# Moving the sums and products of an expert routing from VectorE to GpSimd

## The chip, the core and the metric

The kernel runs on one core of a Trainium2 chip. Its engines are named as in the profile: PE is TensorE (matrix products), DVE is VectorE, ACT is ScalarE, POOL is GpSimd, SP is the engine that here only issues transfers. The metric is the device time of one execution in microseconds (us), the median of several runs.

## The reference

The input is 2 sequences of 1024 tokens with 128 features. The output is `x + attention(layernorm(x)) + moe(layernorm(x))`.

- Attention: 16 heads of 8 features, keys and values from a shared projection `c_kv`, a rotary part of 32 features common to all heads, a causal mask, softmax, output product.
- Mixture of experts: `gout = xn @ Wg.T` gives 8 logits a token; the two largest are chosen, and a softmax over them gives two weights. Each expert computes `silu(x W1 + b1) * (x W2 + b2)` with 256 hidden features, and `W3`, `b3` behind it. The output of a token is the weighted sum over its two experts.

Only the bookkeeping between the two lines above is touched: which row of a buffer each token goes to, which expert each slot of that buffer belongs to, and the biases of that expert.

## The kernel before, in words

**Slots.** The tokens are sorted by expert into a buffer `xbuf` in HBM of 24 slots of 256 rows; an expert has as many whole slots as it needs. `rows_i` says for each token and each of its two choices the row it goes to. `etab` says for each slot the offset of its expert's weights, and `b1_t`, `b2_t` hold the slot's biases. The tables have 26 columns (24 slots and 2 more).

**Columns.** The attention runs over 8 groups of 4 heads (4 groups for a sequence), and a group over 12 columns, so that the program has a counter `n` from 0 to 95. In a column PE makes scores of 128 keys against up to 512 queries for 4 heads (L1032), ACT makes the exponentials (`probs`, L732), POOL sets the part above the diagonal to zero in the diagonal columns (`affine_select`, L613), and PE multiplies with the values two columns later (L981). Columns 0 to 3 and 8 to 11 of a group are diagonal, 4 to 7 are not. PE waits for the mask (`mask_done`) before that product; its instructions run in program order. `probs` has three buffers.

**Ring.** Between those, each column holds items of a ring: products whose row maxima DVE takes for the group after (`max1`, L891 to L894 and L1327; `max2`, L901, L903 and L1332), transposes of results (`oT`, L914 and L1343, L1347), the counting products of the routing (`count`, L932 to L939 and L1350, L1351), and from column 29 on the transposes of the expert inputs (`turn`, L948, copied by ACT at L690). The order is made once by `schedule()`; an item's PSUM bank is free when DVE or ACT has taken the item two places before.

**Routing.** DVE does it in pieces behind the ring's items of given columns (`routing(n)`, L1253): the choice of the two experts in column 4, the rows (`route_rows`) in column 7, the table (`route_table`) in column 12, the bias tables in columns 14 and 16, the weights in column 18. `step` counts an instruction on the semaphore `dve_chain`, and `settle` waits for all of them.

**POOL.** It masks, and from column 10 to column 25 it issues two scatters a column (`scatter`, L591: an indirect transfer of 128 token rows to `xbuf`), 32 in all. The first waits for `rows_ready`. From column 48 on it issues gathers of the results (L602).

**Experts.** SP waits for all scatters (`scattered`) before it loads the first four slots (`load_slot`, L480), and PE's first `turn` waits for that. SP's transfers are issued in program order too: the stores and loads of the maxima (L471, L476), the loads of the next group (L448 to L466) and the slots. At column 48 the experts run (L831 to L841), and they wait for `table_ready`.

## Time and profile before

| | us |
|---|---|
| median of 3 runs | 443.54 (442.21 to 445.09) |
| the profiled execution | 444.41 |
| its span | 442.6 |
| busy: PE / DVE / ACT / POOL | 378.4 / 285.2 / 242.3 / 121.2 |

Over the whole span POOL is busy 27% and DVE 64%. These shares are means over stages that differ much: in the page's table of 40 slices POOL's row has 8, 8, 6, 8 and 5 tenths in the five slices from 111 to 166 us, and 0, 0 and 1 in the three before them. An indirect transfer counts as POOL's busy time here, since POOL writes its descriptors. A row of a timeline gives the start, the time taken, the engine, the line, the operation, its output and inputs and, in brackets, how long the engine was idle before it and what ended that.

### The profile page before, as it was taken

What the parts mean: (1) busy time and instruction counts of PE and PEld (TensorE: products, weight loads), DVE (VectorE), ACT (ScalarE), POOL (GpSimd) and SP (SyncE); (2) the same over time, 40 slices, a digit from 0 to 9 for tenths busy, and PEclk for the clock granted to TensorE, in tenths of its full rate; (3) what the DMA queues carried; (4) which work ended last, traced back from release to release, by engine and by line L of the source; (5) the groups of instructions that cost most, each with busy time, mean ns of one, the idle gap of its engine ahead of it and who ended that gap; (6) DMA issues with size and microseconds to landing.
All of it is one profiled execution on the core that took longest, in us unless ns stands there. A gap on an engine that the chain in (4) does not pass through costs nothing.

```text
span 442.6 us, 8971 instructions
## 1 busy us (share of the span) xinstructions
PE 378.4 (85%) x3272; PEld 201.4 (46%) x3273; DVE 285.2 (64%) x597; ACT 242.3 (55%) x426; POOL 121.2 (27%) x149
## 2 busy tenths in 40 slices
PE   0998676868889989993998999989999999988886
PEld 0478232323433433441447888855534334333334
DVE  4786787878898777671664555564679878881010
ACT  1356092426656556772776344363666665767840
POOL 1100362001886850220020000017036537412020
PEclk9999769869999999996899999999999999999995
DMA  8959253710371183267110111229204801101000
GB/s 290 368 215 178 47 112 70 162 22 1 75 183 47 52 187 90 60 136 107 49 47 1 47 47 47 64 81 190 39 7 94 149 17 28 39 2 49 1 25 24
DMA packets 35995, 38.21 MB, mean 86 GB/s; under 512 B 3408, under 2 KB 27608, under 8 KB 35320
## 3 DMA queue, kind: packets, MB, share of 16 engines
q1 hardware_dynamic: 33608, 32.84, 30.8%
q0 software_dynamic: 2048, 4.20, 3.9%
q10 hardware_dynamic: 304, 0.70, 0.4%
q8 instruction: 23, 0.38, 0.4%
q14 instruction: 12, 0.10, 0.1%
HBM read 13.48 MB, written 11.67 MB: 57 GB/s over the span
## 4 chain that ended last, share of the span: by engine, by line
PE 58%; DVE 12%; DMA 9%; issue 8%; POOL 6%; SPq 3%; ACT 3%; DVEq 0%; POOLq 0%; ACTq 0%
PE ps L981 12%; PE ps L1032 9%; PE ps L891 5%; POOL xbuf L591 5%; PE ps L841 5%; DVE maxima L1332 4%; DVE maxima L1327 4%; PE ps L901 3%; PE ps L831 3%; PE ps L832 2%; PE ps L833 2%; PE ps L892 2%; DMA xin<-xbuf 2%; PE ps L958 2%; PE ps L956 2%
## 5 line engine op out<-in xcount | busy, mean ns | idle before, releaser
L732 ACT ACTIVATE probs<-ps 128x512 f32<-128x512 f32 (+1 forms) x304 | 166.4, 577 | 109.4 <-PE ps L1032 104.9
L1327 DVE TENSOR_REDUCE maxima<-ps 128x1 f32<-128x1024 f32 (+3 forms) x128 | 128.8, 1022 | 47.6 <-PE ps L894 46.1
L613 POOL TENSOR_SCALAR_AFFINE_SELECT probs<-probs 128x512 f32<-128x512 f32 x64 | 41.1, 643 | 240.2 <-ACT probs L732 237.3
L981 PE MATMUL ps<-probs,v_aug 128*9 128x256 f32 (+2 forms) x1280 | 90.8, 364 | 5.3 <-ACT o_sb L702 2.5
L1032 PE MATMUL ps<-stack_b 122*128 122x512 f16 (+3 forms) x288 | 79.8, 331 | 0.3 <-ACT probs L732 0.2
L1332 DVE TENSOR_REDUCE maxima<-ps 128x2 f32<-128x256 f32 (+1 forms) x64 | 50.8, 822 | 15.8 <-PE ps L903 15.5
L891 PE MATMUL ps<-stack_b 120*128 120x512 f16 x96 | 37.7, 392 | 10.2 <-DVE maxima L1327 9.8
L981 PEld LDWEIGHTS ps<-probs,v_aug 128*9 128x9 f32 x1280 | 20.7, 88 | 44.9 <-issue 24.0
L675 ACT ACTIVATE silu<-ps,b_e,scales 128x256 f32<-128x256 f32 x48 | 24.5, 560 | 29.7 <-PE ps L833 29.7
L1279 DVE SCALAR_TENSOR_TENSOR hid<-ps,b_t,silu 128x256 f32<-128x256 f32 x48 | 21.0, 480 | 28.8 <-PE ps L841 24.3
L1032 PEld LDWEIGHTS ps<-stack_b 122*128 122x128 f16 x288 | 24.7, 98 | 23.1 <-issue 8.1
L602 POOL DMA_INDIRECT y_in<-ybuf,rows_i x32 | 32.3, 1009 | 8.1 <-issue 6.4
L591 POOL DMA_INDIRECT xbuf<-x_rows,rows_i x32 | 31.9, 995 | 8.2 <-issue 8.2
L901 PE MATMUL ps<-stack_b 120*128 120x128 f16 (+3 forms) x96 | 24.9, 314 | 6.1 <-DVE maxima L1332 3.5
L831 PE MATMUL ps<-xs,w_hi 128*128 (+1 forms) x96 | 26.3, 274 | 3.9 <-issue 2.5
L1032 PE MATMUL ps<-stack_a 122*128 122x512 f16 (+3 forms) x96 | 28.1, 336 | 1.2 <-ACT probs L732 0.6
L894 PE MATMUL ps<-causal,identb 128*128 128x128 bf16 x128 | 29.1, 227 | 0.0
L892 PE MATMUL ps<-stack_b 120*128 120x512 f16 (+1 forms) x96 | 29.1, 303 | 0.0
L903 PE MATMUL ps<-causal,identb 128*128 128x128 bf16 x128 | 27.3, 232 | 0.0
L832 PE MATMUL ps<-xs,w_hi 128*128 (+1 forms) x96 | 26.2, 273 | 0.0
L833 PE MATMUL ps<-xs,w_lo 128*128 (+1 forms) x96 | 26.2, 273 | 0.0
L841 PE MATMUL ps<-w_sb,hid 128*128 x192 | 25.6, 276 | 0.6 <-DVE xs L1286 0.5
(163 smaller groups left out, 464.9 us busy)
## 6 DMA issues: line engine op xcount, KB each, us to landing
stack_b<-rope_s SPq DMA_DIRECT2D x12, 512.0 KB
xbuf<-zeros SPq DMA_DIRECT2D x1, 3072.0 KB, 21.2
stack_b<-rope_s SPq DMA_DIRECT2D x12, 256.0 KB
xin<-xbuf SPq DMA_DIRECT2D x24, 128.0 KB, 2.4
ybuf<-xs SPq DMA_DIRECT2D x6, 512.0 KB, 3.2
raw<-w SPq DMA_DIRECT2D x2, 1024.0 KB, 8.9
qkbuf<-planes SPq DMA_DIRECT2D x2, 1024.0 KB, 5.4
stack_a<-rope_s SPq DMA_DIRECT2D x6, 256.0 KB, 6.3
```

Source lines behind the costliest of these rows:

```text
L591: pool.indirect_dma_start(xbuf, bass.IndirectOffsetOnAxis(rows_i[:, k * NT + t:k * NT + t + 1], 0), x_rows[:, t, :], None, bounds_check=SL ...
L613: pool.affine_select(out=p, in_=p, compare_op=ALU.is_ge, fill=0.0, base=0, pattern=[[0, G4], [1, PART]], channel_multiplier=-1).then_inc(m ...
L732: act.activation(probs[:, n % 3, j0:j0 + heads, at:BANK], bank(sbank[u], 0, heads * width).rearrange("p (j n) -> p j n", j=heads), ACT.Exp ...
L831: pe.matmul(dst, hi, x_hi, start=True, stop=False)
L841: mm = pe.matmul(bank(4 + k, h * D, (h + 1) * D), hid[:, k, j, h * PART:(h + 1) * PART], parts[j], start=(j == 0), stop=(j == FJ - 1))
L891: pe.matmul(bank(b0), q, stack(slot, (0, QK_ROWS), 1, 0, BANK), start=True, stop=True)
L892: pe.matmul(bank(b0 + 1, 0, end - BANK), q, stack(slot, (0, QK_ROWS), 1, BANK, end), start=True, stop=False)
L901: pe.matmul(bank(b0 + k, 0, end), stack(slot, (0, QK_ROWS), 0, i * PART, end), stack(slot, (0, QK_ROWS), 1, 0, end), start=True, stop=False)
L981: mm = pe.matmul(bank(7, a, z, p0=32 * j, p1=32 * j + HD + 1), v_aug[:, tile, G4 * (g % GPB) + j, :], probs[:, n % 3, j, a:z], start=(kt = ...
L1032: mm = pe.matmul(bank(sbank[u], (j - j0) * width, (j - j0 + 1) * width), stack(slot, (0, ALL_ROWS), 1, kt * PART, (kt + 1) * PART), stack( ...
L1327: ins = dve.tensor_reduce(maxima[:, g % 2, j, i:i + 1], ps[:, b0 * BANK:b0 * BANK + (i + 1) * PART], AX.X, ALU.max)
L1332: ins = dve.tensor_reduce(maxima[:, g % 2, j:j + 2, i], pair[:, :, 0:(i + 1) * PART], AX.X, ALU.max)
```

## The change

The sums and products of three routing pieces go to POOL; comparisons and choices stay on DVE.

- `route_rows` is in POOL's program at column 7, before that column's work. DVE's three comparisons (`route_compare`) come in column 6 and signal `over_ready`.
- `route_table` is at column 13 on POOL. DVE compares at column 12 (`route_ends`, which waits for `rows_ready`) and makes the one-hot table at column 15 (`route_experts`, which waits for `expert_ready`, the clamped expert).
- Both `route_biases` are at column 16 on POOL, before that column's scatters.
- A sum over the 8 experts was one `tensor_reduce` on DVE. On POOL it is `add_up`: three additions of halves, 4, 2 and 1 wide, each waiting for the one before.
- `scalar_tensor_tensor` of the positions becomes a product (`skip`) and an addition.
- `table_ready` is signalled by POOL's last instruction, and DVE too waits for it before the experts.

```diff
+            def add_up(out, part):
+                for half in (E // 2, E // 4):
+                    step(pool.tensor_tensor(part(0, half), part(0, half), part(half, 2 * half), ALU.add))
+                    settle()
+                return pool.tensor_tensor(out, part(0, 1), part(1, 2), ALU.add)
+
+            def route_rows():
+                slots_of, end, start, skip = (per_e[:, i] for i in (1, 2, 3, 5))
+                pool.wait_ge(over_ready, 1)
+                step(add_up(slots_of.unsqueeze(2), lambda a, z: small[:, 0, :, a:z]))
...
+                step(pool.tensor_tensor(small[:, 0], small[:, 1], along(slots_of, E), ALU.mult))
...
+                step(add_up(end.unsqueeze(2), lambda a, z: small[:, 0, :, a:z]))
...
+                step(pool.tensor_tensor(start, end, slots_of, ALU.subtract))
...
+                step(pool.tensor_scalar(skip, start, float(SLOT), None, ALU.mult))
...
+                step(pool.tensor_tensor(pos[:, :, :], pos[:, :, :], along(skip, NT), ALU.add))
...
+                for n in range(TOPK):
+                    step(pool.tensor_tensor(picked[:, n], eq[:, n], pos[:, :, :], ALU.mult))
...
+                pool.tensor_copy(rows_i[:, :], rows_f.rearrange("p k t -> p (k t)")).then_inc(rows_ready, 1)
+
+            def route_table():
+                pool.wait_ge(ends_ready, 1)
+                step(add_up(slot_f[:, 0].unsqueeze(2), lambda a, z: slot_e[:, 0, :, a:z]))
+                settle()
+                pool.tensor_scalar(slot_f[:, 1], slot_f[:, 0], float(E - 1), None, ALU.min).then_inc(expert_ready, 1)
+                pool.wait_ge(expert_ready, 1)
+                step(pool.tensor_scalar(etab[:, :], slot_f[:, 1], float(FF), None, ALU.mult))
+
+            def route_biases(biases, table):
+                for j in range(FJ):
+                    step(pool.tensor_tensor(slot_e[:, 0], slot_e[:, 1],
+                                            along(biases.rearrange("p (e j) -> p j e", j=FJ)[:, j], TAB), ALU.mult))
+                    settle()
+                    last = add_up(table[:, j].unsqueeze(2), lambda a, z: slot_e[:, 0, :, a:z])
...
             for n in range(NG * NCOL):
                 c, kt, at, diagonal = columns(0)[n % NCOL]
+                if n == 7:
+                    route_rows()
+                if n == 13:
+                    route_table()
+                if n == 16:
+                    pool.wait_ge(onehot_ready, 1)
+                    route_biases(w("b1"), b1_t)
+                    pool.wait_ge(b2_scaled, 1)
+                    route_biases(b2_s[:, :], b2_t)
...
+            def route_compare():
+                total, limit = per_e[:, 0], per_e[:, 4]
                 step(dve.tensor_scalar(limit, iota[:, 0:E], float(SLOT), None, ALU.mult))
                 step(dve.tensor_tensor(small[:, 1], along(iota[:, 0:E], E), across(iota[:, 0:E], E), ALU.is_le))
                 settle()
...
+                dve.tensor_tensor(small[:, 0], across(total, E), along(limit, E), ALU.is_gt).then_inc(over_ready, 1)
+
+            def route_ends():
+                dve.wait_ge(rows_ready, 1)
+                dve.tensor_tensor(slot_e[:, 0], along(per_e[:, 2], TAB), across(iota[:, 0:TAB], E), ALU.is_le
+                                  ).then_inc(ends_ready, 1)
+
+            def route_experts():
+                dve.wait_ge(expert_ready, 1)
+                dve.tensor_tensor(slot_e[:, 1], along(iota[:, 0:E], TAB), across(slot_f[:, 1], E), ALU.is_equal
+                                  ).then_inc(onehot_ready, 1)
...
-                elif n == 7:
-                    route_rows()
+                elif n == 6:
+                    route_compare()
                 elif n == 12:
-                    route_table()
-                elif n == 14:
-                    route_biases(w("b1"), b1_t)
-                elif n == 16:
-                    route_biases(b2_s[:, :], b2_t)
-                    dve.sem_inc(table_ready, 1)
+                    route_ends()
+                elif n == 15:
+                    route_experts()
```

What the change does to the order of instructions is best seen on POOL. Before, the program of POOL from column 10 to column 19 (masks L613, scatters L591; a row with x2 stands for two alike):

```order
L613 AFFINE_SELECT probs<-probs 128x4x128 [waits exp_done] x7
L591 DMA xbuf<-x_rows,rows_i 6144x256 [waits rows_split,rows_ready,filled]
L591 DMA xbuf<-x_rows,rows_i 6144x256
L613 AFFINE_SELECT probs<-probs 128x4x128 [waits exp_done]
L591 DMA xbuf<-x_rows,rows_i 6144x256 x2
...
L591 DMA xbuf<-x_rows,rows_i 6144x256 x10
L613 AFFINE_SELECT probs<-probs 128x4x128 [waits exp_done]
```

Behind the mask of column 15 ten scatters follow each other: two of column 15 and eight of columns 16 to 19. In the change, POOL at columns 13 and 16 (its mask is now L699, its scatter L605):

```order
L605 DMA xbuf<-x_rows,rows_i 6144x256 x2
L635 TENSOR_TENSOR slot_e<-slot_e 128x26x4 [waits ends_ready]
L635 TENSOR_TENSOR slot_e<-slot_e 128x26x2 [waits pool_route]
L637 TENSOR_TENSOR slot_f<-slot_e 128x26 [waits pool_route]
L668 TENSOR_SCALAR slot_f<-slot_f 128x26 [waits pool_route]
L670 TENSOR_SCALAR etab<-slot_f 128x26 [waits expert_ready]
L699 AFFINE_SELECT probs<-probs 128x4x128 [waits exp_done]
...
L675 TENSOR_TENSOR slot_e<-slot_e,pack 128x208 [waits onehot_ready]
L635 TENSOR_TENSOR slot_e<-slot_e 128x26x4 [waits pool_route]
L635 TENSOR_TENSOR slot_e<-slot_e 128x26x2 [waits pool_route]
L637 TENSOR_TENSOR b_t<-slot_e 128x26 [waits pool_route]
...
L605 DMA xbuf<-x_rows,rows_i 6144x256 x8
```

Five instructions stand between the scatters of column 12 and the mask of column 13, and sixteen (the last four rows of names four times) between the scatters of column 15 and the eight of columns 16 to 19. The sixteen of `route_rows` stand before the mask of column 8, where POOL had only masks.

On DVE the same stretch, before, from the attn product of column 6 (L1347) to the maxima of column 7 and later:

```order
L1347 TENSOR_TENSOR attn<-ps,rden 128x4x32 [waits dve_chain]
L1327 TENSOR_REDUCE maxima<-ps 128x1 [waits ring_ready] x2
L1192 TENSOR_SCALAR per_e<-pack 128x8
L1193 TENSOR_TENSOR small<-pack 128x64
L1196 TENSOR_TENSOR small<-per_e 128x64 [waits dve_chain]
L1198 TENSOR_REDUCE per_e<-small 128x8 [waits dve_chain]
L1200 TENSOR_TENSOR small<-small,per_e 128x64 [waits dve_chain]
...
L1214 CAST rows_i<-rows_f 128x32 [waits dve_chain]
L1327 TENSOR_REDUCE maxima<-ps 128x1 [waits ring_ready] x6
```

And in the change, with one instruction left at column 12 and one at column 15:

```order
L1392 TENSOR_TENSOR attn<-ps,rden 128x4x32 [waits dve_chain]
L1268 TENSOR_SCALAR per_e<-pack 128x8
L1269 TENSOR_TENSOR small<-pack 128x64
L1271 TENSOR_TENSOR small<-per_e 128x64 [waits dve_chain]
L1372 TENSOR_REDUCE maxima<-ps 128x1 [waits ring_ready] x8
...
L1276 TENSOR_TENSOR slot_e<-per_e,pack 128x208 [waits rows_ready]
...
L1282 TENSOR_TENSOR slot_e<-pack,slot_f 128x208 [waits expert_ready]
```

The eight maxima now follow each other without the rows between them, and the two waits are new.

## Rows read from the trace of the kernel before

**Rows 1.** The page, part 4: the chain that ended last, by engine.
```profile
PE 58%; DVE 12%; DMA 9%; issue 8%; POOL 6%; SPq 3%; ACT 3%; DVEq 0%; POOLq 0%; ACTq 0%
```
**Rows 2.** The chain from 98 to 172 us: start, us, what.
```profile
159.95 7.52 DMA xbuf<-x_rows,rows_i
167.49 2.95 DMA xin<-xbuf
...
170.57 0.62 PE ps L948 x8
```
**Rows 3.** Timeline of POOL: the masks of columns 8, 10, 20, and 26 with 27.
```profile
105.29 0.64 POOL L613 TENSOR_SCALAR_AFFINE_SELECT probs<-probs 128x512 f32<-128x512 f32 x1 [32.50 <-ACT probs L732]
...
111.29 0.64 POOL L613 TENSOR_SCALAR_AFFINE_SELECT probs<-probs 128x512 f32<-128x512 f32 x1 [1.39 <-ACT probs L732]
...
142.39 0.63 POOL L613 TENSOR_SCALAR_AFFINE_SELECT probs<-probs 128x512 f32<-128x512 f32 x1 [1.54 <-ACT probs L732]
...
160.93 1.24 POOL L613 TENSOR_SCALAR_AFFINE_SELECT probs<-probs 128x512 f32<-128x512 f32 x2
```
**Rows 4.** POOL's groups: busy us, mean ns of one, idle before.
```profile
L613 POOL TENSOR_SCALAR_AFFINE_SELECT probs<-probs 128x512 f32<-128x512 f32 x64 | 41.1, 643 | 240.2 <-ACT probs L732 237.3 <-DVEq L1317 2.7
...
L591 POOL DMA_INDIRECT xbuf<-x_rows,rows_i x32 | 31.9, 995 | 8.2 <-issue 8.2
L577 POOL TENSOR_TENSOR w_lo<-raw,w_hi 128x1024 f16<-128x1024 f32 x4 | 8.4, 2125 | 6.1 <-ACT raw L710 6.1
L570 POOL TENSOR_TENSOR x_rows<-xn,x_rows 128x2048 f16<-128x2048 f32 x1 | 4.0, 4050 | 7.1 <-issue 7.1
...
L552 POOL PARTITION_ALL_REDUCE amax_all<-amax x1 | 0.4, 388 | 18.0 <-DVE amax L1089 18.0
...
L1438 POOL MEMSET const-float32-0.0<- 128x1 f32 x1 | 0.1, 100 | 0.3 <-issue 0.3
```
**Rows 5.** Timeline of PE: products that waited, and those with masks 8 and 20.
```profile
107.03 0.39 PE L891 MATMUL ps<-stack_b 120*128 120x512 f16 x1 [1.12 <-DVE maxima L1327]
...
109.26 0.62 PE L981 MATMUL ps<-probs,v_aug 128*9 128x256 f32 x8
...
145.06 0.62 PE L981 MATMUL ps<-probs,v_aug 128*9 128x256 f32 x8
...
161.73 0.41 PE L981 MATMUL ps<-probs,v_aug 128*9 128x128 f32 x8 [1.44 <-POOL probs L613]
...
207.44 1.01 PE L948 MATMUL ps<-identh,xin 128*128 128x128 f16 x8 [6.81 <-DMA xin<-xbuf]
```
**Rows 6.** Timeline of DVE around the rows, and at column 15.
```profile
99.32 0.29 DVE L1347 TENSOR_TENSOR attn<-ps,rden 128x128 f32<-128x128 f32 x1
...
103.07 0.16 DVE L1192 TENSOR_SCALAR per_e<-pack 128x8 f32<-128x8 f32 x1
...
105.93 0.18 DVE L1214 CAST rows_i<-rows_f 128x32 uint32<-128x32 f32 x1
...
125.66 2.22 DVE L1327 TENSOR_REDUCE maxima<-ps 128x1 f32<-128x1024 f32 x2
```
**Rows 7.** Waits from 110 to 172 us: us in total, times, longest.
```profile
PE ps L891 <- DVE maxima L1327: 2.4, 4, 1.2
...
PE ps L901 <- DVE maxima L1332: 2.0, 3, 1.5
```
**Rows 8.** Timeline of POOL at the start: dependent instructions.
```profile
1.48 0.30 POOL L544 TENSOR_SCALAR_AFFINE_SELECT identf<-identf 128x128 f32<-128x128 f32 x1 [0.35 <-POOL causal L542]
1.84 0.29 POOL L547 CAST identh<-identf 128x128 f16<-128x128 f32 x1
```
**Rows 9.** Timeline of SP's transfers.
```profile
188.23 0.32 SPq L471 DMA_DIRECT2D maxbuf<-max_t  x1
...
200.17 1.91 SPq L480 DMA_DIRECT2D xin<-xbuf  x4
```
**Rows 10.** Busy time of each engine, granted clock, DMA share, GB/s.
```profile
208.00:212.50 4.50, 4.50 (x26) 1.91 (x24) 1.30 (x2) 2.65 (x5) 0.00 (x0) 0.50 0.22 64
```

More of the change, by code:

```diff
@@ L384, in build @@
         table_ready = sem("table_ready")
+        pool_route = sem("pool_route")
+        b2_scaled = sem("b2_scaled")
+        over_ready, ends_ready, expert_ready, onehot_ready = (
+            sem(n) for n in ("over_ready", "ends_ready", "expert_ready", "onehot_ready"))
         zeros_ready = sem("zeros_ready")
@@ L605, in gather, with step, settle @@
                                         ).then_inc(gathered[m % YIN], 16)
+            routed = [0]
+            def step(ins):
+                routed[0] += 1
+                return ins.then_inc(pool_route, 1)
+            def settle():
+                pool.wait_ge(pool_route, routed[0])
+            def add_up(out, part):
[3 more added lines that the diff above has]
+                return pool.tensor_tensor(out, part(0, 1), part(1, 2), ALU.add)
@@ new lines, in route_table @@
+            def route_table():
+                pool.wait_ge(ends_ready, 1)
+                step(add_up(slot_f[:, 0].unsqueeze(2), lambda a, z: slot_e[:, 0, :, a:z]))
+                settle()
+                pool.tensor_scalar(slot_f[:, 1], slot_f[:, 0], float(E - 1), None, ALU.min).then_inc(expert_ready, 1)
[5 more added lines that the diff above has]
+                                            along(biases.rearrange("p (e j) -> p j e", j=FJ)[:, j], TAB), ALU.mult))
+                    settle()
+                    last = add_up(table[:, j].unsqueeze(2), lambda a, z: slot_e[:, 0, :, a:z])
+                    if table is b1_t or j < FJ - 1:
+                        step(last)
+                        settle()
+                    else:
+                        last.then_inc(table_ready, 1)
@@ L1187, in route_choices @@
                 dve.tensor_tensor(sel[:, :, :], eq[:, 0], eq[:, 1], ALU.add).then_inc(sel_ready, 1)
-            def route_rows():
-                total, slots_of, end, start, limit = (per_e[:, i] for i in range(5))
+            def route_compare():
+                total, limit = per_e[:, 0], per_e[:, 4]
                 step(dve.tensor_scalar(limit, iota[:, 0:E], float(SLOT), None, ALU.mult))
@@ L1194, in route_rows @@
                 settle()
-                step(dve.tensor_tensor(small[:, 0], across(total, E), along(limit, E), ALU.is_gt))
-                settle()
-                step(dve.tensor_reduce(slots_of, small[:, 0], AX.X, ALU.add))
-                settle()
-                step(dve.tensor_tensor(small[:, 0], small[:, 1], along(slots_of, E), ALU.mult))
-                settle()
-                step(dve.tensor_reduce(end, small[:, 0], AX.X, ALU.add))
-                settle()
-                step(dve.tensor_tensor(start, end, slots_of, ALU.subtract))
@@ L1205, in route_rows @@
-                settle()
-                step(dve.scalar_tensor_tensor(out=pos[:, :, :], in0=along(start, NT), scalar=float(SLOT),
-                                              in1=pos[:, :, :], op0=ALU.mult, op1=ALU.add))
-                settle()
-                for n in range(TOPK):
-                    step(dve.tensor_tensor(picked[:, n], eq[:, n], pos[:, :, :], ALU.mult))
-                settle()
-                step(dve.tensor_reduce(rows_f[:, :, :], picked[:, :, :, :], AX.X, ALU.add))
@@ L1229, in route_biases @@
-            def route_biases(biases, table):
-                for j in range(FJ):
-                    step(dve.tensor_tensor(slot_e[:, 0], slot_e[:, 1],
-                                           along(biases.rearrange("p (e j) -> p j e", j=FJ)[:, j], TAB), ALU.mult))
-                    settle()
-                    step(dve.tensor_reduce(table[:, j], slot_e[:, 0], AX.X, ALU.add))
-                    settle()
+                dve.tensor_tensor(small[:, 0], across(total, E), along(limit, E), ALU.is_gt).then_inc(over_ready, 1)
@@ L1289, in experts @@
                 dve.sem_inc(y_done, 2)
+                dve.wait_ge(table_ready, 1)
                 for k in range(2):
```

33 lines of the change are left out of this document (14 added, 19 removed).

## The prediction

> **What bounds the kernel now.** I read the views from coarse to fine. The page's chain of what ended last comes first: TensorE holds 58% of it, and POOL 6%, about 27 us [rows 1]. A share of POOL in that chain is the thing to explain, because POOL is the engine that gets work here. The reader should next look at the same chain between 98 and 172 us: its last links there are the last scatter with its landing (7.52 us), the load of the first expert inputs (2.95 us), and the transposes that TensorE can start only then [rows 2]. The timeline of POOL shows what stands ahead of that last scatter. From the mask of column 10 at 111.29 us to the masks of columns 26 and 27 at 160.93 us it works through 32 scatters and 14 masks, and waits for another engine in one place: 1.54 us before the mask of column 20 at 142.39 us [rows 3]. A scatter takes 995 ns and some 0.25 us of issue around it (8.2 us over 32) [rows 4]. From column 20 on a column costs POOL (160.93 - 142.39) / 6 = 3.09 us [rows 3], and TensorE waits on it: 1.44 us for a mask at 161.73 us [rows 5]. So in this stretch the order is: exponentials of a column, its mask and two scatters on POOL, then the product with the values on TensorE two columns later.
>
> DVE is the other party. Its routing stands at 103.07 to 106.11 us (rows of the slots) [rows 6], the table and the biases behind it; TensorE waits 1.12 us for a maximum behind the first piece [rows 5], and 2.4 + 2.0 us for maxima between 110 and 172 us [rows 7].
>
> **The change, part by part.**
>
> *Rows of the slots (column 7).* DVE loses nine of its twelve instructions there, 3.04 us from start to end less the 0.6 us of the three comparisons, which now stand behind the attn product at 99.32 us, where DVE had nothing to do [rows 6]. What comes back is at most the 1.12 us that TensorE waits at 107.03 us. Behind it the mask of column 10 starts at about 110.2 instead of 111.29 us. I take **-1.1 us** on the start of POOL's chain.
>
> POOL gets 16 instructions for it. No instruction as small as these with two inputs is in the trace, so the price is an estimate: the two-input ones take 2125 ns for 1024 columns and 4050 ns for 2048 [rows 4], which is 1.88 ns a column and 0.20 us fixed. An instruction that waits for the one before starts 0.06 us after its end (1.48 + 0.30, then 1.84) [rows 8]. For widths of 32, 16, 8, 64, 32, 16, 8, 8, 8, three times 128, again 128, 64, 32 and the cast that makes 4.7 us, and 0.9 us of handing over: 5.6 us. They start when the comparisons are done, near 100.3 us, and end near 105.9 us. POOL is idle there for 32.5 us before the mask of column 8 at 105.29 us [rows 3]; that mask moves to 105.9 us, and TensorE asks for it at 109.26 us [rows 5]. So they cost **nothing**, and the cover is 109.26 - 105.9 - 0.64, some 2.7 us. If it were gone, this would be added in full at the start of the chain.
>
> *Table of experts (column 13).* Five instructions on POOL ahead of the mask of column 13, behind six scatters: widths of 104, 52, 26 and twice 26: 0.40 + 0.30 + 0.25 + 0.20 + 0.20, and 5 x 0.06: **+1.65 us**, all of it between scatters that have no gap. DVE keeps its comparison (column 12) and its one-hot (column 15), whose wait should be over: POOL clamps the expert near 121 us, and DVE comes there between the two maxima at 125.66 us [rows 6].
>
> *Bias tables (column 16).* Sixteen instructions on POOL, ahead of eight scatters: four times a product of 208 and sums of 104, 52, 26: 0.59 + 0.40 + 0.30 + 0.25 = 1.54 us, times 4 is 6.16 us, and 16 x 0.06: **+7.1 us**. DVE loses eight instructions there. TensorE will gain some of its 4.4 us of waits [rows 7], but only to stand longer later: it used the mask of column 20 at 145.06 us [rows 5], will ask for it some 2 us earlier, and POOL is not ready.
>
> *Sum on the chain.* Before, POOL is free at 142.39 - 1.54 = 140.85 us. Now 140.85 - 1.1 + 1.65 + 7.1 = 148.5 us, so the mask of column 20 starts **6.1 us** later than before. The idle 1.54 us is what the slack pays of the 8.75 us. From there POOL goes on at 3.09 us a column with no further slack, the last scatter and its landing move by the same, and so do the input load and the transposes, where TensorE has only 0.52 us of waiting to give. Behind them nothing has a time of its own: the loads that TensorE waits for at 207.44 us (6.81 us) [rows 5] are issued by SP at 200.17 us, in order behind a store of maxima at 188.23 us [rows 9], and that one hangs on DVE and TensorE.
>
> *A cost that is hidden.* TensorE will stand still for about 6 us before the product of column 20 (ready near 143 us, mask near 149.2 us). After its 6.81 us of standing at 207 us the granted clock was 0.50, the lower level (1.2 GHz), for the next 4.5 us, with TensorE busy all of it [rows 10]. At that level it does half the work, so 2 to 2.5 us are lost. I count nothing: TensorE's waits for POOL behind column 20 (1.44 us in one row) and POOL's 3.09 us a column cover it, and in full it would add up to 1 us.
>
> *Bounds of the price.* The cheapest instruction of POOL is a memset of one column, 0.10 us [rows 4]; with 0.06 us between, the 21 instructions on the chain cost 3.4 us, and the delay is 3.4 - 1.1 - 1.54 = 0.8 us. The dearest small one is the reduction over partitions, 0.39 us [rows 4], and the longest handing over 0.35 us [rows 8]: 21 x 0.74 = 15.5 us, a delay of 12.9 us, and the 16 instructions of the rows would then end at 112.1 us and eat their cover, 2 to 3 us more. I stay with the line through the two-input rows, since these are the same operation on the same engine.
>
> *A rule against it.* The arrays are read as 26 rows of 4, 2 and 1 columns. The trace has a product-like instruction that reads 16 separate rows of 128 (4050 ns for 2048 columns), and it is no dearer by the column than the one with 1024 in a piece (2125 ns) [rows 4]: breaks between rows cost nothing that shows. The Trainium skill, GPSIMD Engine Reference, section Performance pitfalls for Q7 kernels, says that every small read command costs about 102 cycles that do not overlap with the one before, unless one access pattern takes them all. With one command a row, and 52 row reads in a sum of 26 rows, an estimate by that page (85 ns at 1.2 GHz) is 4.4 us an instruction, and the sum would end beyond 500 us; with one command an instruction it says what I took.
>
> **Profile against runs.** The profiled execution took 444.4 us (span 442.6 us), the median of three runs is 443.5 us, 0.9 us less. So the profile of the change should show 450.5 us, and its median about **449.7 us**. I take 1%, some 4.4 us, as what a measurement of this kernel tells from no change: 439.1 to 448.0 us is the same.
>
> **Rivals.**
> - *Forecast*: the delay is 4 to 9.5 us, 447.5 to 453 us. Chance 0.57.
> - *POOL's small instructions are cheap*, 0.16 to 0.3 us each with their handing over: delay 0.8 to 3.7 us, 444.3 to 447.3 us. For it: the memset. Against it: that one reads nothing. Chance 0.15, all of it within 1%.
> - *The delay is given back* where TensorE waits 6.81 us for its input loads at 207 us. It would take away 4 us or more, if SP had issued those loads at a fixed time; 443.5 to 446 us. Against it stands SP's order, above. Chance 0.06, within 1%.
> - *Faster: DVE is the bound from column 6 to 18.* The mechanism is DVE's queue of maxima: the place is 103 to 133 us, the price TensorE's 1.12 + 2.4 + 2.0 = 5.5 us of waits for maxima, which gives 438 us. It decides if POOL's 21 instructions take less than its 1.54 us of idle time and what the earlier start gives, 2.6 us together, and if POOL has slack in its 3.09 us a column, which the rows do not show. Chance 0.06. The Trainium skill, Perfetto Trace Analysis, section Optimizing Scalar/DVE Operations, holds that moving work from a saturated DVE to another engine, even this one, may pay; the trace agrees that DVE holds TensorE up there, and disagrees on POOL being free.
> - *POOL's small instructions are dear*, 0.5 to 0.74 us each: delay 9.5 to 16 us, 453 to 460 us; DVE would then also wait for the clamped expert at column 15. Chance 0.13.
> - *Each row of an access pattern costs time.* From the rows: a mask with 4 rows of 128 takes 643 ns, one with a single row 0.30 us [rows 4, 8], so a row could cost at most 0.114 us; the 15 sums of 26 rows on the chain would cost some 40 us more: 490 us. The 16-row instruction speaks against it, which would leave 2.2 us for 2048 columns. The rule above is this rival's. Chance 0.03.
>
> **The numbers.** Likeliest 449.7 us. The range leaves out the faster case, the cheapest part of the second, the upper half of the dear one and the last: 445 to 456 us. Faster 0.06; same 0.15 + 0.06 and a little of the forecast's lower edge, 0.22; slower 0.72.
>
> **What would show it.** In the profile of the change: the mask of column 8 still before 109 us; the scatters of column 16 start some 10 us after the mask of column 15; the mask of column 20 at 148 to 149 us without idle time before it; one wait of TensorE for a mask of 5 to 7 us near 143 to 149 us, with a lower granted clock behind it; the last scatter near 166 us; DVE with no wait at its one-hot. The sizes of the sums of 26 rows, 0.25 to 0.4 us, settle which of the price rivals holds. I am wrong if the mask of column 20 has idle time before it, or if the last scatter is late and the end is not.

## The result, and the profile after

The change makes the kernel slower. Its median is **450.99 us** (4 runs, 449.34 to 451.98), beside 443.81 us for the kernel before in as many runs taken beside it: ratio **1.0119** (95% interval 1.0074 to 1.0165). This ratio, to which the interval belongs, is not the quotient of the two medians, which is 1.016. The prediction was 449.7 us, in a range of 445 to 456, that is 1.4% above the 443.54 us that it started from. The profiled execution took 451.40 us with a span of 449.6 us, 6.99 us more than before.

From the page: the busy time of each engine, and the engines' shares of the chain that ended last.

```profile
PE 378.9 (84%) x3272; PEld 200.8 (45%) x3273; DVE 279.7 (62%) x577; ACT 241.9 (54%) x426; POOL 133.4 (30%) x186
...
PE 61%; DVE 12%; issue 7%; DMA 6%; POOL 5%; SPq 4%; ACT 3%; DVEq 0%; POOLq 0%; ACTq 0%
```

POOL is busy 30% of the time and 5% of the chain. Neither number shows what happened. The timeline of POOL does, as before in [rows 3] (start in us, busy us, engine, line; in brackets the idle time before the row and what ended it):

```profile
101.59 0.55 POOL L635 TENSOR_TENSOR small<-small 128x32 f32<-128x32 f32 x2 [27.40 <-DVE small L1271]
...
107.16 0.21 POOL L661 CAST rows_i<-rows_f 128x32 uint32<-128x32 f32 x1
107.33 0.64 POOL L699 TENSOR_SCALAR_AFFINE_SELECT probs<-probs 128x512 f32<-128x512 f32 x1
111.44 0.64 POOL L699 TENSOR_SCALAR_AFFINE_SELECT probs<-probs 128x512 f32<-128x512 f32 x1 [1.39 <-ACT probs L818]
121.23 0.81 POOL L635 TENSOR_TENSOR slot_e<-slot_e 128x104 f32<-128x104 f32 x2
...
122.83 0.32 POOL L670 TENSOR_SCALAR etab<-slot_f 128x26 int32<-128x26 f32 x1
123.09 0.63 POOL L699 TENSOR_SCALAR_AFFINE_SELECT probs<-probs 128x512 f32<-128x512 f32 x1
...
132.45 0.65 POOL L675 TENSOR_TENSOR slot_e<-slot_e,pack 128x208 f32<-128x208 f32 x1
...
139.77 0.23 POOL L637 TENSOR_TENSOR b_t<-slot_e 128x26 f32<-128x26 f32 x1
140.48 1.01 POOL L605 DMA_INDIRECT xbuf<-x_rows,rows_i  x1 [0.47 <-issue]
...
150.42 0.66 POOL L699 TENSOR_SCALAR_AFFINE_SELECT probs<-probs 128x512 f32<-128x512 f32 x1
...
168.00 0.97 POOL L605 DMA_INDIRECT xbuf<-x_rows,rows_i  x1 [0.30 <-issue]
168.97 1.24 POOL L699 TENSOR_SCALAR_AFFINE_SELECT probs<-probs 128x512 f32<-128x512 f32 x2
```

The three pieces measure 107.37 - 101.59 = 5.8 us (rows), 1.86 us (table, to the mask of column 13) and 140.00 - 132.45 = 7.55 us (biases). The mask of column 20 starts at 150.42 us where it was 142.39 us, and the 1.54 us of idle time before it are gone: the row has no bracket. From there POOL goes on at 3.09 us a column as before, (168.97 - 150.42) / 6, up to the last scatter at 168.00 us.

Of the 8.03 us by which mask 20 is later, 1.41 us are not the change's. The whole run is later by 1.4 us already at 67 us (mask of column 0 at 68.41 us, against 67.00 before), ahead of the first of the moved instructions. Over all runs below this start lies anywhere from 66.2 to 69.4 us, whatever the edit, so from here on places are given from the mask of column 0. Mask 20 then moved by **6.6 us**, and so did the masks of columns 26 and 27.

TensorE in the same stretch, against [rows 5]:

```profile
107.18 0.38 PE L977 MATMUL ps<-stack_b 120*128 120x512 f16 x1
...
123.87 0.84 PE L1067 MATMUL ps<-probs,v_aug 128*9 128x256 f32 x16 [1.78 <-POOL probs L699]
...
127.05 0.41 PE L1067 MATMUL ps<-probs,v_aug 128*9 128x128 f32 x8 [1.53 <-POOL probs L699]
...
151.23 1.04 PE L1067 MATMUL ps<-probs,v_aug 128*9 128x256 f32 x8 [5.81 <-POOL probs L699]
...
216.40 1.01 PE L1034 MATMUL ps<-identh,xin 128*128 128x128 f16 x8 [7.26 <-DMA xin<-xbuf]
```

The wait of 1.12 us at 107 us has gone. In its place stand 1.78 us for mask 13 (behind the table), 1.53 us for mask 14 and 5.81 us for mask 20. The first two are not in the prediction. The wait for the input loads, 6.81 us before at 207 us, is now 7.26 us: nothing was given back there.

The same as sums: TensorE's waits from 100 to 250 us (us in total, times, longest), first of the kernel before:

```profile
PE ps L891 <- DVE maxima L1327: 3.5, 5, 1.2
PE ps L981 <- POOL probs L613: 2.1, 3, 1.4
```

and of the change:

```profile
PE ps L1067 <- POOL probs L699: 10.7, 5, 5.8
...
PE ps L977 <- DVE maxima L1372: 1.1, 3, 0.4
```

Waits for DVE's maxima went from 3.5 to 1.1 us in this row, waits for POOL's masks from 2.1 to 10.7 us. DVE was relieved, and TensorE waits longer, for another engine. Nothing shows that POOL and DVE slow each other in their work: over the whole run the maxima (L1327, now L1372) take 1022 ns on average in both profiles, and the masks 643 and 641 ns.

Last, the windows of the new wait and behind it (busy us and count of PE, PEld, DVE, ACT, POOL, then granted clock, DMA share, GB/s):

```profile
145.00:151.20 6.20, 0.41 (x4) 0.13 (x3) 1.12 (x2) 0.88 (x2) 4.86 (x6) 0.88 0.16 53
151.20:158.00 6.80, 6.77 (x60) 2.61 (x61) 3.30 (x5) 1.74 (x3) 5.79 (x7) 0.61 0.13 41
158.00:166.00 8.00, 7.75 (x72) 3.76 (x69) 6.58 (x10) 5.17 (x11) 6.74 (x9) 1.00 0.50 110
```

TensorE was busy 0.41 of 6.2 us, and then worked at a mean granted clock of 0.61 of 2.4 GHz, nearer to the lower level (1.2 GHz) than to the upper. POOL meanwhile was busy 5.79 of 6.8 us, with masks and scatters at its own pace.

### The profile page after: what moved, and what is told of

It is laid out like the page before. It is cut to its first block, busy times and chain, and to the rows that moved or that the text cites. A ratio compares the mean times of both kernels' runs of the same rounds, so it can differ in the third digit from the quotient of the medians.

```text
span 449.6 us, 8986 instructions
## 1 busy us (share of the span) xinstructions
PE 378.9 (84%) x3272; PEld 200.8 (45%) x3273; DVE 279.7 (62%) x577; ACT 241.9 (54%) x426; POOL 133.4 (30%) x186
## 3 DMA queue, kind: packets, MB, share of 16 engines
q0 software_dynamic: 2048, 4.20, 3.9%
## 4 chain that ended last, share of the span: by engine, by line
PE 61%; DVE 12%; issue 7%; DMA 6%; POOL 5%; SPq 4%; ACT 3%; DVEq 0%; POOLq 0%; ACTq 0%
PE ps L1067 14%; PE ps L1118 10%; PE ps L977 6%; DVE maxima L1377 5%; PE ps L927 5%; DVE maxima L1372 4%; PE ps L987 3%; SPq L462 3%; PE ps L978 3%; PE ps L917 3%; POOL xbuf L605 3%; PE ps L918 2%; PE ps L919 2%; DMA stack_a<-rope_s 2%; PE ps L1044 2%
## 5 line engine op out<-in xcount | busy, mean ns | idle before, releaser
L1372 DVE TENSOR_REDUCE maxima<-ps 128x1 f32<-128x1024 f32 (+3 forms) x128 | 129.1, 1022 | 60.2 <-PE ps L980 58.9
L1067 PE MATMUL ps<-probs,v_aug 128*9 128x256 f32 (+2 forms) x1280 | 92.0, 369 | 13.9 <-POOL probs L699 10.7
L699 POOL TENSOR_SCALAR_AFFINE_SELECT probs<-probs 128x512 f32<-128x512 f32 x64 | 40.9, 641 | 205.0 <-ACT probs L818 202.0
L605 POOL DMA_INDIRECT xbuf<-x_rows,rows_i x32 | 31.7, 992 | 8.4 <-issue 8.4
## 6 DMA issues: line engine op xcount, KB each, us to landing
xbuf<-zeros SPq DMA_DIRECT2D x1, 3072.0 KB, 20.1
```

Source lines behind the costliest of these rows:

```text
L605: pool.indirect_dma_start(xbuf, bass.IndirectOffsetOnAxis(rows_i[:, k * NT + t:k * NT + t + 1], 0), x_rows[:, t, :], None, bounds_check=SL ...
L699: pool.affine_select(out=p, in_=p, compare_op=ALU.is_ge, fill=0.0, base=0, pattern=[[0, G4], [1, PART]], channel_multiplier=-1).then_inc(m ...
L1067: mm = pe.matmul(bank(7, a, z, p0=32 * j, p1=32 * j + HD + 1), v_aug[:, tile, G4 * (g % GPB) + j, :], probs[:, n % 3, j, a:z], start=(kt = ...
L1372: ins = dve.tensor_reduce(maxima[:, g % 2, j, i:i + 1], ps[:, b0 * BANK:b0 * BANK + (i + 1) * PART], AX.X, ALU.max)
```

## The experiments

Theory A is the prediction's: POOL's masks and scatters of columns 10 to 25 are one chain, and what is put into it comes out at the end. The rivals are that the end hangs on something else that the change also moved (the rows piece, the dates of DVE's routing, the load of the inputs), and that only one of the chain's two users (TensorE behind the masks, the expert inputs behind the last scatter) carries it. The diffs are against the change. "Mask 20", "mask 27" and "turn" are the starts of these masks and of the first copy of the transposed expert inputs, less the start of mask 0, in one profile each. Mask 27 mostly stands in one row with mask 26; its start is taken some 0.6 us behind that of the row.

| kernel | median us | ratio to before (95%) | mask 20 | mask 27 | turn |
|---|---|---|---|---|---|
| before | 443.8 to 445.9 | 1 | 75.4 | 94.5 | 104.9 |
| change | 450.99 | 1.0119 (1.0074-1.0165) | 82.0 | 101.2 | 112.0 |
| change, again | 452.02 | 1.0140 (1.0095-1.0185) | 81.8 | 100.9 | 111.2 |
| e1 rows alone | 443.68 | 0.9946 (0.9920-0.9972) | 74.1 | 93.2 | 103.4 |
| e2 tables alone | 452.70 | 1.0139 (1.0098-1.0179) | 82.8 | 102.0 | 113.0 |
| e3 tables late | 441.51 | 0.9900 (0.9864-0.9937) | 72.1 | 91.2 | 101.6 |
| e4 more sums | 459.18 | 1.0297 (1.0263-1.0332) | 88.9 | 108.0 | 119.1 |
| e6 last scatters late | 446.92 | 1.0023 (0.9994-1.0052) | 74.0 | 90.6 | 106.9 |
| e7 e6, turns late | 444.63 | 0.9965 (0.9933-0.9997) | 74.2 | 90.8 | 112.9 |
| e8 change, turns late | 454.63 | 1.0185 (1.0126-1.0244) | 81.7 | 100.9 | 121.9 |
| e9 e3, turns late | 444.17 | 0.9961 (0.9925-0.9998) | 72.2 | 91.4 | 112.4 |
| e10 wide sums | 448.99 | 1.0079 (1.0048-1.0111) | 79.7 | 98.8 | 109.2 |
| e5 tables late, on DVE | 442.42 | 0.9941 (0.9916-0.9966) | 71.8 | 91.0 | 103.2 |
| e12 e3, scatters early | 447.67 | 1.0028 (1.0001-1.0055) | 74.2 | 90.5 | 108.0 |

The kernel before had 443.81 us beside the change, 445.58 beside e1 to e4, 445.87 beside e6 to e9 and 445.61 beside the others, so kernels are compared by their ratios. The quotient of the medians lies 0.4 points above the ratio for the change and within 0.2 points of it for every other kernel, so a difference of a few tenths of a point between two kernels is not taken as shown. e3, e5, e9 and e12 also have a wait for `rows_ready` in `route_weights` on DVE, which their shortened diffs leave out.

**Rows alone on POOL (e1)**

```diff
                 if n == 7:
                     route_rows()
-                if n == 13:
-                    route_table()
-                if n == 16:
-                    ... both route_biases
+    (on DVE as before: route_table at column 12, route_biases at 14 and 16)
```

> Only the rows of the slots are on POOL (column 7); the table and both bias tables are on DVE in columns 12, 14 and 16, as before the change. Theory A (the time is set by POOL's chain of masks and scatters from column 10 to 25, and the rows are hidden before it): the chain starts some 1.2 us earlier and has nothing added, so about 442.6 us where before is 443.8, and 1 to 2 us of idle time stay before the mask of column 20. Theory B (the loss is in what the engines wait for each other at the new hand-overs, wherever the pieces stand): the rows have such a hand-over too, so more than 443.8 us, 445 or so.

Measured: 0.9946, faster by 0.5%. Its mask 20 keeps the idle time that it had before:

```profile
143.24 0.63 POOL L692 TENSOR_SCALAR_AFFINE_SELECT probs<-probs 128x512 f32<-128x512 f32 x1 [1.56 <-ACT probs L811]
```

It comes 1.3 us earlier (74.1 against 75.4) and the turn 1.5 us. So the piece that was costed at nothing costs nothing, and the gain at the start of the chain reaches the end. The time expected was 0.3% less than before (442.6 against 443.8 us); it is 0.5%.

**Tables alone on POOL (e2)**

```diff
-                if n == 7:
-                    route_rows()          # POOL
+                elif n == 7:
+                    route_rows()          # DVE, as before; POOL keeps table and biases
```

> The rows are on DVE in column 7 as before the change; table and bias tables are on POOL in columns 13 and 16. Theory A: no earlier start, 9.4 us more on the chain less the 1.54 us of idle time: 7.9 us, so about 451.7 us, at or a little above the change itself. Theory B: as the change or less, since one hand-over is gone: 449 to 451 us.

Measured: 1.0139, mask 20 at 82.8. The whole loss sits in table and biases. Without the rows' gain of 1.3 us mask 20 is 0.8 us later than in the change; in the time that much can't be told from the change (intervals overlap).

**The same instructions, behind the chain (e3)**

```diff
-                if n == 13:
+                if n == 28:
                     route_table()
-                if n == 16:
                     pool.wait_ge(onehot_ready, 1)
                     route_biases(w("b1"), b1_t)
...
-                elif n == 12:
+                elif n == 27:
                     route_ends()
-                elif n == 15:
+                elif n == 29:
                     route_experts()
```

> As the change, but table and bias tables stand on POOL at column 28, behind the last scatter and the masks of columns 26 and 27, where POOL has no work until column 32; DVE's comparison is in column 27 and its one-hot in column 29. Theory A: the chain is as in the run with the rows alone, so 442 to 442.8 us. Theory B (hand-overs, the clock after them): the hand-over at column 29 costs as that at column 15 did, 445 us or more.

Measured: 441.51 us, **0.9900** (0.9864 to 0.9937): faster than before and than the change, which has the same instructions on the same engines. POOL at columns 20 and 28:

```profile
140.38 0.66 POOL L698 TENSOR_SCALAR_AFFINE_SELECT probs<-probs 128x512 f32<-128x512 f32 x1
...
160.29 0.74 POOL L635 TENSOR_TENSOR slot_e<-slot_e 128x104 f32<-128x104 f32 x2
...
166.18 0.64 POOL L675 TENSOR_TENSOR slot_e<-slot_e,pack 128x208 f32<-128x208 f32 x1 [4.05 <-DVE slot_e L1281]
...
176.82 0.64 POOL L698 TENSOR_SCALAR_AFFINE_SELECT probs<-probs 128x512 f32<-128x512 f32 x1 [3.28 <-ACT probs L817]
```

The sums lie behind the masks of columns 26 and 27, and before and behind them POOL even waits (4.05 us for the one-hot, 3.28 us for the next exponential). Mask 20 is 3.3 us earlier than before, 2.0 us earlier than in e1, and also has no idle time before it: with DVE relieved in columns 12 to 16 the exponential of column 20 is ready before POOL gets there. The prediction had counted this gain, out of TensorE's 4.4 us of waits for maxima, as worth nothing in the change, since there POOL is late itself. Here POOL is not late; e5 below shows how much of it becomes time.

**More sums in the chain (e4)**

```diff
-                    route_biases(w("b1"), b1_t)
+                    for _ in range(3):
+                        route_biases(w("b1"), b1_t)
```

> As the change, with the first bias table computed three times in place of once at column 16: 16 more instructions on POOL, some 7.4 us by the 1.86 us that a half table takes in the trace of the change. Theory A: all of it is added: 451.0 + 7.4 = 458.4 us, the mask of column 20 at 157.8 us. If the stretch behind has slack that the change has not used up, less: 453 to 456 us.

Measured: 1.0297, mask 20 at 88.9, that is 6.9 us behind the change; the turn is 7.0 us behind it. TensorE's wait grew with it:

```profile
157.03 1.04 PE L1068 MATMUL ps<-probs,v_aug 128*9 128x256 f32 x8 [12.84 <-POOL probs L700]
```

12.84 us where the change has 5.81. The ratio rose by 1.6 to 1.8 points, 7 to 8 us. So added POOL time in this chain comes out nearly in full: 16 more instructions, 7.4 us by the prices measured in the change, put mask 20 off by 6.9 us and the end by 7 to 8 us.

**Which user carries it (e6 to e9)**

```diff
+SCATTERS[28] = SCATTERS.pop(25)          # e6, e7: last scatters behind the biases
-                if n == 16:
+                if n == 28:               # e6, e7: biases (the table stays at 13)
-XT0 = 29
+XT0 = 33                                  # e7, e8, e9: inputs turned 4 columns later
```

In e6 the masks are early and only the last scatters late. Early means as in e1: beside e3 mask 20 is 1.9 us later, as the table stays at column 13, and mask 27 is not. The edit also moves the place of SP's wait for the scatters from column 26 to column 29, behind a store and load of maxima; SP waits there for 0.4 us. In e8 (the change) both are late, and in e9 (e3) neither, but in both the inputs are needed four columns later. e7 is e6 with the inputs needed later.

> The chain of POOL has two users behind it, TensorE's products with the masked probabilities, and the load of the expert inputs, which waits for the last scatter. This run parts them: rows and table as in the change, but the bias tables stand at column 28, behind the masks of columns 26 and 27, and the two scatters of column 25 stand behind them, at column 28. So the masks are on time and the last scatters late by some 8 us. Theory A1 (the last scatter and the input load set the time): 448 to 451 us, as the change. Theory A2 (the late masks set it): 442 to 444 us.

> As the run with the late scatters alone, and the transposes of the expert inputs start at column 33 in place of 29, so that no one needs the inputs in the time by which they are late. Theory A1: the loss of that run is gone, 441 to 444 us, unless the later start costs something itself (the control, below, tells). Theory A2: as the run with the late scatters.

> The change itself, with the transposes of the expert inputs from column 33 on. Here masks and scatters are both late, and only the need for the scatters is put off. If the load of the inputs alone carries the delay on: 443 to 445 us. If the late masks are enough to keep it (TensorE has stood 5.8 us for the mask of column 20 and has nothing to catch up with): 449 to 451 us. I expect the second.

> The control: table and bias tables on POOL at column 28, as in the run that stood at 441.5 us, and the transposes from column 33 on. Nothing is late in it, so it tells what the later start itself costs or gives: 441 to 443 us if nothing. If it gives some us, the input load was a bound of the kernel before too.

Measured: e6 1.0023 (446.92 us), e7 0.9965, e8 1.0185 (454.63 us), e9 0.9961. e6 lies between the two theories' ranges, and e8 above the range expected for it. POOL and TensorE in e6:

```profile
168.12 0.97 POOL L606 DMA_INDIRECT xbuf<-x_rows,rows_i  x1 [0.30 <-issue]
```

```profile
172.72 1.01 PE L1035 MATMUL ps<-identh,xin 128*128 128x128 f16 x8 [4.77 <-DMA xin<-xbuf]
```

Both users carry it. *The masks*: e8 is 2.2% behind e9, as the change is behind e3 (2.2 to 2.4%), although in e8 the inputs had four columns more; TensorE's waits for masks are 10.8 us in e8, as in the change. In the change itself TensorE's first turn, at 179.08 us, stands 0.97 us and by the profile for a maximum of DVE, and in its second profile 0.25 us for the inputs: there the masks carry nearly all of the delay. *The last scatter*: e6 is 1.2% behind e3 (some 5.5 us), its turn is 5.3 us later, and TensorE stands 4.77 us for the inputs. With the inputs needed later, e7 and e9 are level (0.9965, 0.9961), so the 2 us by which mask 20 of e7 is later cost nothing. Turning later has a price of its own: e9 is 0.6% behind e3, some 2.7 us. So moving the user alone doesn't help either.

**The change once more, and sums over both halves at once (e10)**

```diff
                 for j in range(FJ):
-                    ... product into slot_e[:, 0], then settle() and add_up over 26 rows
+                    step(pool.tensor_tensor(slot_e[:, j], slot_e[:, FJ], along(by_half[:, j], TAB), ALU.mult))
+                settle()
+                last = add_up(..., lambda a, z: both[:, :, a:z])      # 52 rows: 10 instructions for 16
```

> The change once more, unaltered, beside the three others of this call, so that they can be compared with it on the same chip. By its first four runs it takes 1.2% more than before: about 451 us where before is 445.6.

> As the change, with the bias tables at column 16 in ten instructions in place of sixteen: both halves of a table are summed at once (52 rows in place of 26). The work by the column is the same. If the price of these small instructions is mostly a fixed part for each (0.2 us and the hand-over), the stretch takes 7.5 - 6 x 0.28 = 5.8 us and the kernel 1.7 us less than the change. If it is by the column or by the row, nothing is gained. Theory A: what is gained there is gained in the end.

Measured: 1.0140 for the change, 1.0079 for e10 (452.02 and 448.99 us; the intervals overlap a little, 1.0095 to 1.0185 and 1.0048 to 1.0111). For the wider table e10 makes `slot_e` three parts in place of two and lets `topf` use the memory of `comb`. The stretch of the biases in e10:

```profile
131.20 1.25 POOL L676 TENSOR_TENSOR slot_e<-slot_e,pack 128x208 f32<-128x208 f32 x2
132.53 1.07 POOL L635 TENSOR_TENSOR slot_e<-slot_e 128x208 f32<-128x208 f32 x2
133.68 0.28 POOL L637 TENSOR_TENSOR b_t<-slot_e 128x52 f32<-128x52 f32 x1
...
136.48 0.28 POOL L637 TENSOR_TENSOR b_t<-slot_e 128x52 f32<-128x52 f32 x1
```

136.76 - 131.20 = 5.6 us for the same arithmetic, where the change has 7.55 us. Six instructions fewer give 2.0 us (1.7 were expected), and mask 20 comes 2.1 us earlier. Of the 7.55 us more than half is the fixed part: 16 times some 0.2 us and 0.07 us of handing over is 4.3 us.

**Late, but on DVE (e5)**

```diff
+                elif n == 28:
+                    route_table()                     # DVE, with tensor_reduce as before
+                elif n == 29:
+                    route_biases(w("b1"), b1_t)
+                elif n == 30:
+                    route_biases(b2_s[:, :], b2_t)
```

> The rows on POOL at column 7, but the table and the bias tables on DVE at columns 28, 29 and 30. It parts the engine from the place: if it is the later place alone that makes the kernel with both on POOL at column 28 faster than before (by 1%), this one is as fast, 0.99 of before. If the engine counts (DVE's 5 us there stand before maxima that TensorE waits for), it is 0.995 to 1.0.

Measured: 0.9941. Up to column 27 it is e3 (mask 27 at 91.0 and 91.2), then the turn is 1.5 us later, and in TensorE's waits from 155 to 172 us maxima are back:

```profile
PE ps L970 <- DVE maxima L1379: 2.1, 3, 1.0
```

The expectation had 0.99 if the place alone makes e3's gain, and 0.995 to 1.0 if the engine counts; the result is nearer to the second. The run to set beside it is e1, which has the same pieces on the same engines and the tables early: 0.9946. So on DVE the later place gives next to nothing: mask 20 is 2.2 us earlier than in e1, and the turn 0.2 us. Of e3's 1.0% the rows account for 0.5, and the rest, 0.4%, shows only with the tables late and on POOL. The intervals of e3 and e5 touch (0.9864 to 0.9937, 0.9916 to 0.9966), so that part isn't settled. What the place does decide is whether tables on POOL cost or give: the change against e3.

**e3 with all scatters two columns earlier (e12): a miss**

```diff
-SCATTER0 = 10
+SCATTER0 = 8                              # on top of e3
```

> The fastest version so far (rows on POOL at column 7, table and bias tables on POOL at column 28), and the scatters start at column 8 in place of 10, two a column as before. POOL is idle 2.8 us between the masks of columns 8 and 10; theory A says that the whole chain behind it moves up by that, and that the scatters end two columns earlier: 2 to 4 us less than that version, so 0.982 to 0.986 of before. If TensorE or DVE are the bound by now, no more than 1 us less.

Measured: 1.0028, 447.67 us, slower than e3 by 1.3%, where 0.982 to 0.986 was expected. The expectation failed in two places. The first is on POOL. Ahead of mask 20 now stand 24 scatters in place of 20, and the four more (1.28 us each) outweigh the 2.8 us of idle time that they fill: mask 20 is 2.1 us later than in e3, and mask 27 is 0.7 us earlier. TensorE's waits for masks hardly show it (3.7 us in all, 3.5 in e3). The second is on SP. SP's timeline in e12:

```profile
156.37 1.92 SPq L494 DMA_DIRECT2D xin<-xbuf  x4
158.34 0.46 SPq L485 DMA_DIRECT2D maxbuf<-max_t  x1
162.29 0.62 SPq L490 DMA_DIRECT2D stack_b<-maxbuf  x1
163.04 5.10 SPq L462 DMA_DIRECT2D stack_a<-rope_s  x4
```

and in e3:

```profile
149.09 0.31 SPq L485 DMA_DIRECT2D maxbuf<-max_t  x1
150.44 0.62 SPq L490 DMA_DIRECT2D stack_b<-maxbuf  x1
...
165.58 2.17 SPq L494 DMA_DIRECT2D xin<-xbuf  x4
```

The constant also sets the place in SP's program at which it waits for all scatters before it loads the inputs. Two columns earlier, this wait comes ahead of the store of the maxima, which then goes at 158.34 instead of 149.09 us, and TensorE's next group stands for it (the weight loads of TensorE; the turn is 6.3 us later than in e3):

```profile
164.46 0.10 PEld L1117 LDWEIGHTS ps<-stack_b 122*128 122x128 f16 x1 [5.08 <-DMA stack_b<-maxbuf]
```

SP waited 20.1 us in that one place. The last scatter did come 4.1 us earlier than in e3 (154.11 against 157.95 us, less the starts). A version that scatters early and leaves SP's wait where it was has not been tried, so what early scatters alone are worth stays open, and that SP's wait makes up the whole loss is argued from this one wait and not shown.

## Why the prediction was right

*What bounds the kernel.* POOL's masks and scatters with one slack of 1.54 us: right. The idle time is gone, and e1 to e4 move mask 20, mask 27 and the turn the same way. Of the two ways behind the chain that the prediction named, the masks and the input load, the change is held up by the masks; the first turn waits for the inputs for 0.5 us at most in the profiles of before and of the change, for 1.1 us in e2 and e4, and for 4.77 us in e6.

*Gain at the start, -1.1 us.* Measured 1.26 us at TensorE's product at 107 us, 1.3 us in e1. Right, and the wait named for it (1.12 us for a maximum) is the one that went.

*Rows, 5.6 us hidden.* Measured 5.8 us, ending at 107.4 us (106.0 without the late start; predicted 105.9). TensorE had no wait for the mask behind it, and e1 shows no cost.

*Table, +1.65 us, and biases, +7.1 us.* Measured 1.86 and 7.55 us, in sum 0.66 us more. Groups of POOL in the change (count, busy us, mean ns of one, idle time before them), where [rows 4] gave the line 0.20 us + 1.88 ns a column:

```profile
L635 POOL TENSOR_TENSOR slot_e<-slot_e 128x104 f32<-128x104 f32 x5 | 2.1, 414 | 0.3
L635 POOL TENSOR_TENSOR slot_e<-slot_e 128x52 f32<-128x52 f32 x5 | 1.4, 284 | 0.4
L675 POOL TENSOR_TENSOR slot_e<-slot_e,b_s 128x208 f32<-128x208 f32 x2 | 1.3, 652 | 0.2
...
L637 POOL TENSOR_TENSOR b_t<-slot_e 128x26 f32<-128x26 f32 x4 | 1.0, 259 | 0.3
L635 POOL TENSOR_TENSOR picked<-picked 128x128 f32<-128x128 f32 x1 | 0.5, 456 | 0.1
...
L670 POOL TENSOR_SCALAR etab<-slot_f 128x26 int32<-128x26 f32 x1 | 0.3, 316 | 0.1
L668 POOL TENSOR_SCALAR slot_f<-slot_f 128x26 f32<-128x26 f32 x1 | 0.3, 296 | 0.1
```

The sums were taken at 0.40, 0.30 and 0.25 us and measure 0.414, 0.284 and 0.259: the line drawn through two instructions of 1024 and 2048 columns held for 26. The product was 0.59 and measures 0.65 (+0.25 us over four), the two of a tensor and a scalar were 0.20 and measure 0.30 and 0.32 (+0.2 us), and the handing over is 0.07 to 0.08 us instead of 0.06 (+0.3 us). With them went the cheap and the dear price rival.

*Each row of a pattern costs time (0.03).* Refuted: 26 rows of 4 columns take 414 ns, and by the line through unbroken pieces 395. A penalty of 0.114 us a row would make it some 3 us. e10 says the same of 52 rows. The Trainium skill, GPSIMD Engine Reference, section Performance pitfalls for Q7 kernels, has a price of about 102 cycles for each small read command of a kernel written for that engine's cores. At a command a row that would be 52 of them in such a sum; by its 414 ns this elementwise instruction does not pay that way.

*Mask of column 20, +6.1 us, at 148.5 us.* Measured +6.6 us by the distance to mask 0, and 150.42 us on the clock, which is 149.0 us less the late start of 1.4 us. The step was 0.5 us short: 0.66 us by the prices, less 0.16 us by the gain at the start. The scatters of column 16 start 11.1 us after the mask of column 15 (140.48 - 129.34; some 10 were predicted), and the mask of column 8 at 107.33 us, before 109.

*TensorE stands 5 to 7 us, at half clock afterwards, and that costs nothing.* It stood 5.81 us; the clock was 0.61 over the next 6.8 us; and POOL kept 3.09 us a column, with TensorE waiting 1.4 us again for column 27. Right, for that stretch. Not foreseen were the 1.78 and 1.53 us for masks 13 and 14, behind the table. POOL has no idle time between column 15 and mask 20, so they did not move the chain.

*DVE no wait at its one-hot.* Right (start in us, busy us):

```profile
126.48 0.66 DVE L1282 TENSOR_TENSOR slot_e<-pack,slot_f 128x208 f32<-128x208 f32 x1
```

*The last scatter near 166 us.* 168.00 us, 166.6 us less the late start; predicted to 0.6 us.

*Nothing is given back at 207 us (0.06 for the rival).* Right: that wait grew to 7.26 us (6.79 us in the second profile of the change), and the turn is 7.1 us later than before, by the distance to mask 0 (112.0 against 104.9).

*The faster case, DVE the bound (0.06).* Its condition, that POOL's extra time is under its slack, fails in the change by 6 us. Where it is met, in e3, the gain is 1.0%, some 4.4 us, beside the 5.5 us that the prediction allowed for. The Trainium skill, Perfetto Trace Analysis, section Optimizing Scalar/DVE Operations, says that offloading from a saturated DVE, even to GpSimd, may make sense, and also that it might not help, as the two share a read port. Both outcomes stand here, in two programs with the same split of work between the engines, 2.2 to 2.4% apart; the port does not show as what parts them, since POOL's product of 208 columns takes 0.64 to 0.65 us in the change and 0.63 to 0.64 us in e3.

*The sum.* The profile came out 0.9 us above the 450.5 us predicted, and the parts don't match as well as the total. Late start +1.4 us (chance, not in the sum), chain +0.5 us, and about 1 us more between mask 20 and 210 us (+9.0 us there, less 1.4 and 6.6). Against them the end of the run was cheaper. The last 10.6 us before (window, then columns as above):

```profile
432.00:442.60 10.60, 6.44 (x19) 4.20 (x17) 0.69 (x1) 0.60 (x1) 0.00 (x0) 0.50 0.09 25
```

and in the change:

```profile
439.00:449.60 10.60, 5.57 (x24) 3.70 (x22) 1.24 (x3) 0.60 (x1) 0.00 (x0) 0.70 0.09 25
```

The granted clock there was 0.70 instead of 0.50, with 0.9 us less of matmul time. This belongs to the execution and not to the change: in the second profile of the change the last 10.6 us have 0.52 and 6.41 us, as before the change, and in e3 0.71 and 5.58 us. The same second profile does not have the 1 us between mask 20 and 210 us either: by the distance to mask 0 mask 20 is 6.4 us later than before, the product behind the input loads 6.2 us, and the end of the span 6.1 us. So the sum of 6.1 us is right for the mechanism, and that the first profile ends within 0.9 us of the forecast is in part luck: the late start and the extra 1 us were offset by a cheaper end. Where the other 1.1 us between 210 us (+9.0 us) and the end (+7.0 us) of the first profile went was not settled.

## What to carry to other kernels

An engine's share of busy time doesn't say whether it has room: look for idle time inside the chain that sets the dates, and put added work behind the last link (here column 28) and not where its operands happen to be ready. The same 21 instructions cost 1.2 to 1.4% in front and were part of a 1.0% gain behind, of which the rows at column 7 gave 0.5. Where the fixed price of an instruction outweighs its elements, as here at 26 rows, count instructions before elements. And a constant that places work on one queue may place a wait on another: read every in-order queue that uses it before moving it.

## What the runs showed of the hardware

Not expected, or not known before:

- POOL's two-input elementwise instructions lie near one line from 8 to 2048 columns, about 0.2 us and 1.9 to 2.2 ns a column (202 ns at 8, 259 at 26, 414 at 104, 644 to 652 at 208, 4050 at 2048), broken into rows or not. Those of a tensor and a scalar are dearer when small: 279 ns at 8 columns, 296 and 316 at 26.
- A dependent POOL instruction starts 0.07 to 0.08 us after the one before.
- After standing 5.81 us TensorE ran at a mean of 0.61 of its clock for 6.8 us though always busy. No delay of POOL's chain shows from it: POOL kept its 3.09 us a column.
- The granted clock at the end of a run differs between executions of one kernel (0.70 and 0.52 over the last 10.6 us of the change), with 0.8 us of matmul time between them.
- The first 67 us of a run vary by some 3 us from one execution to another (mask 0 at 66.2 to 69.4 us). Places in two traces are best compared from a common instruction ahead of the edit.
